# The fp4 stage's last group worked tile by tile, and the transfers of the blocked preparation issued by three engines

## The chip, the cores and the metric

One Trainium2 chip, eight cores. Cores 0 to 3 hold one sequence of 1024 tokens, cores 4 to 7 the other; the four cores of a sequence do the same work up to the last attention, of which each keeps a quarter of the tokens. No core waits for another. The time is device microseconds of the slowest core; lower is better.

## The reference

Four pre-norm layers on x of shape (2, 1024, 128), each an attention and a feed-forward part. Two parts matter here. The first feed-forward part (fp4):

```python
def fp4_quant_dequant(x):
    xb = x.reshape(shape[:-1] + (shape[-1] // BLOCK, BLOCK))
    scale = jnp.max(jnp.abs(xb), axis=-1, keepdims=True) / 6.0
    scale = jnp.maximum(scale, jnp.float32(1e-12))
    xn = xb / scale
    idx = jnp.searchsorted(_MID, jnp.abs(xn))
    q = _GRID[idx] * jnp.sign(xn) * scale
    return q.reshape(shape)
gate = fp4_linear(x, w_gate)
y = fp4_linear(x, w_up)
h = jax.nn.silu(gate) * y
return fp4_linear(h, w_down)
```

with 352 hidden features and blocks of 16. And the attention of the third layer (blocked), 16 heads of 8, with a mask by blocks of 64 tokens:

```python
block_scores = jnp.einsum('bhid,bhjd->bhij', q_mean, k_mean) / np.sqrt(D)
block_mask = block_scores > THRESH
full_mask = full_mask | eye
scores = jnp.where(full_mask, scores, -jnp.inf)
```

## The kernel before, in words

The kernel is written engine by engine: each stage is a block, in which every engine has its own list of instructions, in the order written, and semaphores between them. A block ends when all engines have ended their lists; then all go on to the next block. There is no scheduler.

**The fp4 stage** (fp4_mlp, from L1395) takes the 1024 tokens in two groups (CHUNKS) of four tiles (TPC) of 128 tokens. For a group of the hidden activations h, VectorE runs scales and nine operations (fp4_value, k from 0 to 8, L1355 to L1380), each over the whole group, 128 x 1408; the ninth (L1380) multiplies by the block's scale and writes h. Then `tail(g)` on TensorE turns the group: three slices of features (tiles_h) by four tiles, 12 transposes into banks 4 to 6 (L1465). ScalarE's `copy_h` copies each bank of 128 x 512 to ht (L1516). TensorE then makes 12 products with the down weights into bank 7 (L1472), and VectorE's `add(g)` adds that bank to x (L1571). The tail of the first group lies beside the second group's quantising; the tail of the last lies beside nothing. After it the block ends (L1402) and the next layer norm starts (L179).

**The blocked preparation** (blocked_prepare, from L2137) makes queries and keys in two groups of 512 tokens. Each of the two is split in three bf16 parts (casts L2241 on ScalarE, rests L1654 on VectorE for the queries, on GpSimd for the keys), and SyncE stores the parts in DRAM (`store_rows`, L1630, three transfers for each of queries and keys and group) and, when all have landed (L1647), loads them back as the stacks of the first quad of heads (`load_quad`, L1640, four transfers for each). The masks: VectorE writes `far` (L2276), TensorE spreads it (L2188) for ScalarE to copy (L2224), and SyncE moves eight pieces of it into q_stack (`move_masks`, L2332). SyncE's order is: hot rows (L2338), stores of group 0, the eight mask transfers, stores of group 1, loads of the query stack, loads of the key stack, and waits at the end for hot_moved and masks_moved:

```python
            for g in range(CHUNKS):
                if g == CHUNKS - 1:
                    move_masks(0)
                for k in range(2):
                    sp.wait_ge(split[k], 5 * g + 5)
                    store_rows(sp, scratch, parts, written, k, g)
            load_rows(sp, scratch, (q_stack, k_stack), written, stacked, 0)
```

In the next block (blocked_attention, from L2354) TensorE's first product (L2551) waits for `stacked[0]`, which all eight loads count up, and SyncE goes on at once with the loads of the next quads. VectorE's first instruction there is the memset L2956.

Of the kernel before, what the change touches and what calls it, by code (L numbers as in the profile page):

```python
# [10 lines left out]
ALU = mybir.AluOpType  # L11
# [1383 lines left out]
def fp4_mlp(nc, c, w):  # L1395
# [6 lines left out]
    with ExitStack() as ctx:  # L1402
# [19 lines left out]
        h_turned, ht_ready, y_done, added = sem("h_turned"), sem("ht"), sem("y"), sem("added")  # L1422
        block = ctx.enter_context(nc.Block())
# [10 lines left out]
        def _(pe):  # L1434
# [23 lines left out]

            def tail(g):

                pe.wait_ge(step, (of_h + g + 1) * FP4_STEPS)
                wait_from(pe, ht_ready, tiles_h * g)
                for f in range(tiles_h):
                    for j in range(TPC):
                        mm = pe.transpose(c.bank(4 + f)[0:width[f], j * P:(j + 1) * P],  # L1465
                                          h[g % 2][:, j, f * P:f * P + width[f]], c.ident[:, :])
                    mm.then_inc(h_turned, 1)
                wait_from(pe, added, g)
                pe.wait_ge(ht_ready, tiles_h * (g + 1))
                for j in range(TPC):  # L1470
                    for f in range(tiles_h):
                        mm = pe.matmul(c.bank(7)[:, j * P:(j + 1) * P], ht[0:width[f], f, j * P:(j + 1) * P],  # L1472
                                       down[0:width[f], f, :], start=(f == 0), stop=(f == tiles_h - 1))
                mm.then_inc(y_done, 1)
# [6 lines left out]
            tail(CHUNKS - 1)  # L1481

        @block.scalar
        def _(act):
# [32 lines left out]

            def gates(g):
                for j in range(TPC):
                    t = g * TPC + j  # L1520
                    act.wait_ge(gate_done, t + 1)
                    wait_from(act, h_ready, t - 1)
                    act.activation(gated[t % 2][:, :], c.bank(t % 2)[:, 0:hidden], ACT.Silu).then_inc(gate_act, 1)
# [22 lines left out]
            copy_h(CHUNKS - 1)  # L1546

        @block.vector
        def _(dve):
# [9 lines left out]
            def quantise(n, between=lambda k: None):  # L1559
# [3 lines left out]
                for k in range(FP4_VALUES):  # L1563
                    fp4_value(dve, k, src, blocks, bufs, step, signs, shifted, n * FP4_STEPS, n)
                    if k in pauses:
                        between(pauses.index(k))
# [20 lines left out]
            for g in range(CHUNKS):  # L1587
# [4 lines left out]
                else:  # L1592
                    quantise(of_h + g)
                if g:
                    add(g - 1)
            add(CHUNKS - 1)
# [540 lines left out]
def blocked_prepare(nc, c, w, consts, q_stack, k_stack, v, diag, hot, mask_t, mask_q, tables, stacked, ut):  # L2137
# [8 lines left out]
    with ExitStack() as ctx:  # L2146
# [21 lines left out]

        @block.tensor
# [44 lines left out]
        def _(act):  # L2214
# [49 lines left out]
            copy_masks(0)  # L2264

# [45 lines left out]

        @block.gpsimd
        def _(pool):
            ones = v[:, 0:NARROW * TPB * BVDH].rearrange("p (n d) -> p n d", d=BVDH)
            pool.memset(ones[:, :, BVDH - 1:BVDH], 1.0)
            for g in range(CHUNKS):
                part = parts[1][g % 2]
                take_rest(pool, rest[1][:, :], full[1][:, :], part[:, 0, :], split[1], 5 * g + 1)
                take_rest(pool, rest[1][:, :], rest[1][:, :], part[:, 1, :], split[1], 5 * g + 3)

        @block.sync
        def _(sp):
            def mask_rows(h):
                return slice(64 * h + MASK_AT, 64 * h + MASK_AT + MASK_ROWS)

            def move_masks(b):

                sp.wait_ge(mask_step, 3 * b + 2)
                for h in range(2):
                    for slot in range(4):  # L2330
                        first = 64 * h + NBLK * slot
                        sp.dma_start(q_stack[mask_rows(h), b * HEADS // 2 + slot:(b + 1) * HEADS // 2:4, :],  # L2332
                                     far[first:first + MASK_ROWS, :, :].rearrange("p (f b) i -> p f (b i)", f=2)
                                     ).then_inc(masks_moved, 16)

# [5 lines left out]
            for g in range(CHUNKS):  # L2341
                if g == CHUNKS - 1:
                    move_masks(0)
# [3 lines left out]
            load_rows(sp, scratch, (q_stack, k_stack), written, stacked, 0)  # L2347
# [949 lines left out]
```

## Time and profile before

| | us |
|---|---|
| time, median of 3 runs | 937.41 (934.77 to 937.66) |
| the profiled execution, its own time | 942.42 |
| its span, slowest core (core 4) | 940.6 |
| spans of the eight cores | 923.8 to 940.6 |
| mean granted TensorE clock, slowest core | 0.835 |
| busy: TensorE / VectorE / ScalarE / GpSimd | 720.8 / 619.0 / 479.1 / 110.9 |

The profile is of core 4. The fp4 stage's last group ends at about 114 us, the blocked preparation lies between 475 and 508 us. Times of rows are microseconds from the span's start; a row "x12" merges that many records of one line that follow each other, and its duration is that from the first's start to the last's end. PEclk is the granted TensorE clock, 0.50 for 1.2 GHz and 1.00 for 2.4 GHz. SPq rows are the issues of transfers on SyncE's queue, not the transfers.

### The profile page before, as it was taken

How to read it: one execution, taken by the hardware profiler on the slowest of the kernel's cores; microseconds unless marked ns; L12 is line 12 of the kernel's file. 1: busy time of each engine (PE TensorE's matmuls, PEld its weight loads, DVE VectorE, ACT ScalarE, POOL GpSimd, SP SyncE). 2: the span in 40 equal slices, each digit the busy share in tenths (PEclk: the TensorE clock that was granted, in tenths of full speed). 3: DMA queues.
4: the chain of work that ended last, by engine and by line, in shares of the span. 5: the costliest groups of instructions: out<-in, count | busy, mean ns of one | idle time of the engine just before them, and what ended most of it. 6: DMA issues, size and time to landing. Idle time of an engine off the chain costs nothing. (4 is left out here: it accounts for less than half of the span.)

```text
span 940.6 us, 18057 instructions; the slowest of 8 cores (923.8 to 940.6 us)
## 1 busy us (share of the span) xinstructions
PE 720.8 (77%) x7182; PEld 448.2 (48%) x7188; DVE 619.0 (66%) x1275; ACT 479.1 (51%) x879; POOL 110.9 (12%) x164
## 2 busy tenths in 40 slices
PE   5746577799999972999762589899997856757858
PEld 2623534555555542788640134454443544622438
DVE  4879664566666656798853898777882137248637
ACT  3455353566666632232261289787888613132642
POOL 0000010011111100322020010201102003000013
PEclk9857688699999995699975599999999966577979
DMA  2000010000000004000047100000000002036000
GB/s 66 1 1 1 22 42 1 2 1 1 1 2 2 1 1 145 1 1 1 9 136 183 36 1 1 2 3 2 3 2 2 3 14 80 20 110 193 2 2 7
DMA packets 21009, 25.95 MB, mean 28 GB/s; under 512 B 3243, under 2 KB 16573, under 8 KB 20798
## 3 DMA queue, kind: packets, MB, share of 16 engines
q1 hardware_dynamic: 20926, 24.79, 9.2%
q8 instruction: 58, 0.95, 0.4%
q14 instruction: 25, 0.20, 0.1%
HBM read 18.76 MB, written 5.24 MB: 26 GB/s over the span
## 5 line engine op out<-in xcount | busy, mean ns | idle before, releaser
L2858 DVE TENSOR_REDUCE blm_tops<-psum 128x16 f32<-128x1024 f32 x128 | 150.5, 1218 | 29.5 <-PE psum L2551 29.0
L2708 ACT ACTIVATE blm_e<-psum 128x512 f32<-128x512 f32 x256 | 136.2, 618 | 6.6 <-PE psum L2575 4.9
L1177 ACT ACTIVATE wide_e<-psum,wide_minus_top 128x1024 f32<-128x1024 f32 x64 | 71.7, 1120 | 58.3 <-DVE wide_minus_top L1263 58.3
L1263 DVE TENSOR_REDUCE wide_minus_top<-psum 128x1 f32<-128x1024 f32 x64 | 75.4, 1220 | 23.2 <-PE psum L1035 23.2
L1268 DVE COPY wide_et<-psum 128x512 f32<-128x512 f32 x64 | 44.2, 691 | 46.5 <-PE psum L1053 46.5
L2551 PE MATMUL psum<-blk_k_stack,blk_q_stack 64*128 64x512 bf16 x256 | 55.1, 427 | 25.3 <-DMA blk_k_stack<-rows_blk 12.9
L2590 PE MATMUL psum<-blm_e,blk_v 128*32 128x256 f32 x1024 | 70.8, 395 | 0.3 <-ACT blm_e L2708 0.3
L2575 PE MATMUL psum<-blk_q_stack,blk_k_stack 64*128 64x256 bf16 x512 | 56.7, 285 | 16.8 <-ACT blk_ut L2727 11.1
L1053 PEld LDWEIGHTS psum<-identity,wide_e 64*128 64x128 f32 x1024 | 42.8, 147 | 32.0 <-issue 29.8
L1071 PE MATMUL psum<-wide_et,wide_v 128*64 128x512 f32 x224 | 55.3, 614 | 0.4
L273 PE MATMUL psum<-identity,x_norm 128*128 128x128 f32 x50 | 14.8, 449 | 51.4 <-DVE x_norm L208 51.4
L453 ACT ACTIVATE moe_gated<-psum,moe_w 128x512 f32<-128x512 f32 x34 | 23.4, 689 | 57.3 <-PE psum L54 57.3
L46 POOL TENSOR_TENSOR moe_w_part<-moe_w,moe_w_part 128x256 fp32r<-128x256 f32 x33 | 23.9, 728 | 220.9 <-DVE moe_w_part L41 220.9
L1053 PE MATMUL psum<-identity,wide_e 64*128 64x64 f32 x1024 | 49.5, 237 | 0.2
L2575 PEld LDWEIGHTS psum<-blk_q_stack,blk_k_stack 64*128 64x128 bf16 x512 | 19.3, 96 | 63.6 <-ACT blm_e L2708 33.1
L1035 PE MATMUL psum<-wide_k_high,wide_q_high 64*128 64x512 f32 x128 | 36.1, 527 | 14.9 <-ACT wide_e L1177 11.2
L414 PE MATMUL psum<-moe_w,moe_prod 128*128 128x128 f32 x336 | 46.5, 280 | 0.7 <-issue 0.4
L414 PEld LDWEIGHTS psum<-moe_w,moe_prod 128*128 128x128 f32 x336 | 45.1, 196 | 3.7 <-issue 1.0
L52 PE MATMUL psum<-moe_x_part,moe_w_part 128*128 128x512 f32 (+1 forms) x100 | 42.6, 426 | 4.6 <-DVE moe_w_part L41 4.3
L2727 ACT COPY blk_ut<-psum 128x512 f32<-128x512 f32 x64 | 38.7, 605 | 13.4 <-PE psum L2590 12.8
L1182 ACT COPY wide_et<-psum 128x512 f32<-128x512 f32 x64 | 37.6, 588 | 10.3 <-PE psum L1053 9.5
L2590 PEld LDWEIGHTS psum<-blm_e,blk_v 128*32 128x32 f32 x1024 | 27.2, 111 | 29.0 <-ACT blm_e L2708 12.0
(400 smaller groups left out, 1496.2 us busy)
## 6 DMA issues: line engine op xcount, KB each, us to landing
moe_w<-in_l1f_weights_dram SPq DMA_DIRECT2D x4, 774.0 KB, 8.9
moe_w<-in_l3f_weights_dram SPq DMA_DIRECT2D x4, 768.0 KB, 7.8
rows_blk<-blk_ut SPq DMA_DIRECT2D x4, 384.0 KB, 3.0
blk_l2a_consts<-in_l2a_consts_dram SPq DMA_DIRECT2D x1, 1089.0 KB, 5.0
rows_blk<-blk_ut SPq DMA_DIRECT2D x4, 256.0 KB, 3.2
blk_q_stack<-rows_blk SPq DMA_DIRECT2D x8, 128.0 KB, 2.8
blk_k_stack<-rows_blk SPq DMA_DIRECT2D x8, 128.0 KB, 2.8
rot_k_stack<-rows_rot SPq DMA_DIRECT2D x8, 128.0 KB, 2.9
```

Of the source, the lines that this page charges most:

```text
L52: pe.matmul(out, left_high, right_high, start=True, stop=False)
L414: mm = pe.matmul(y_ps[n % 2][:, j * P:(j + 1) * P], prod[n % (lag + 1)][:, j * P:(j + 1) * P], w[:, e, 2 * P:3 * P], start=True, stop=True)
L1053: mm = pe.transpose(turn_ps[j][:, k * dh:(k + 1) * dh], e[h][rows, k // TPC ^ swap, at:at + P], c.ident[rows, dh * j:dh * j + dh])
L1071: mm = pe.matmul(u_ps[dh * h:dh * h + dh, :], v[:, b * TPB + k, at:at + dh], et[half % 2][:, h, k, :], start=(k == 0), stop=(k == TPB - 1))
L1177: act.activation(e[h][:, :, :], score_ps(T, h), ACT.Exp, bias=minus_top[:, T, h:h + 1], accum_out=l[:, T, h:h + 1]).then_inc(exp_ready, 1)
L1263: dve.tensor_reduce(minus_top[:, T, h:h + 1], score_ps(T, h), AX.XY, ALU.max, negate=True).then_inc(top_ready, 1)
L1268: dve.tensor_copy(turned_to(T, h, 0), by_key_tile(turn_ps[0])).then_inc(et_dve, 1)
L2551: mm = pe.matmul(out[:, h, :], q_stack[rows_of(h), gp, t * P:(t + 1) * P], k_stack[rows_of(h), gp, lo:lo + BANK], start=True, stop=True)
L2575: mm = pe.matmul(out[h][:, at:at + 2 * P], k_stack[rows_of(h), gp, keys], q_stack[rows_of(h), gp, q], start=True, stop=inside)
L2590: mm = pe.matmul(av_ps[32 * j:32 * j + 32, h * 2 * P:(h + 1) * 2 * P], v_window(n, 2 * p + h, 4 * half + j), e[(16 * n + part) % 3][:, h, ...
L2708: act.activation(out, shared("exp", n, x, h), ACT.Exp, scale=SCALE).then_inc(exp_done, 1)
L2858: dve.tensor_reduce(tops[n % 2][:, 2 * p:2 * p + 2, t, lo // BLK:(lo + BANK) // BLK], src.rearrange("p h (b j) -> p h b j", j=BLK), AX.X, ...
```

## The change

In the fp4 stage the ninth operation of the last group is done as four of 128 x 352, one for each tile; each lets TensorE turn that tile (`last_tail`: three transposes, into bank 4 or 5 by turns), ScalarE copy it with two copies (`copy_last_h`, 128 x 2x128 and 96 x 128), and TensorE make its three down products (`down_tile`) into a bank of its own (0 to 3), with the turning of the next tile ahead of them. VectorE adds the four banks one by one. In the blocked preparation the eight mask transfers are issued by GpSimd, at the end of its list, and the four loads of the key stack by ScalarE, at the end of its list; the stores and the loads of the query stack stay with SyncE.

```diff
--- before.py
+++ after.py
@@ -1420,6 +1420,7 @@
             sem(x) for x in ("step", "signs", "turned", "copied", "shifted", "evens"))
         gate_done, up_done, gate_act, h_ready = sem("gate"), sem("up"), sem("gate_act"), sem("h")
         h_turned, ht_ready, y_done, added = sem("h_turned"), sem("ht"), sem("y"), sem("added")
+        tile_ready = sem("tile")
         block = ctx.enter_context(nc.Block())
 
         def job(n):
@@ -1455,6 +1456,28 @@
                     wait_from(pe, h_ready, t - 1)
                     pe.matmul(c.bank(2 + t % 2)[:, 0:hidden], c.xt[:, t * P:(t + 1) * P], wt[:, 1, 0:hidden],
                               start=True, stop=True).then_inc(up_done, 1)
+
+            def last_tail(g):
+
+                for j in range(TPC):
+                    pe.wait_ge(tile_ready, j + 1)
+                    if j >= 2:
+                        pe.wait_ge(ht_ready, tiles_h * g + 2 * (j - 1))
+                    for f in range(tiles_h):
+                        mm = pe.transpose(c.bank(4 + j % 2)[0:width[f], f * P:(f + 1) * P],
+                                          h[g % 2][:, j, f * P:f * P + width[f]], c.ident[:, :])
+                    mm.then_inc(h_turned, 1)
+                    if j:
+                        down_tile(g, j - 1)
+                down_tile(g, TPC - 1)
+
+            def down_tile(g, j):
+
+                pe.wait_ge(ht_ready, tiles_h * g + 2 * (j + 1))
+                for f in range(tiles_h):
+                    mm = pe.matmul(c.bank(j)[:, 0:P], ht[0:width[f], f, j * P:(j + 1) * P],
+                                   down[0:width[f], f, :], start=(f == 0), stop=(f == tiles_h - 1))
+                mm.then_inc(y_done, 1)
 
             def tail(g):
 
@@ -1478,7 +1501,7 @@
                 products(g)
                 if g:
                     tail(g - 1)
-            tail(CHUNKS - 1)
+            last_tail(CHUNKS - 1)
 
         @block.scalar
         def _(act):
@@ -1514,6 +1537,14 @@
                 for f in range(tiles_h):
                     act.wait_ge(h_turned, tiles_h * g + f + 1)
                     act.copy(ht[0:width[f], f, :], c.bank(4 + f)[0:width[f], :]).then_inc(ht_ready, 1)
+
+            def copy_last_h(g):
+                act.wait_ge(y_done, g)
+                for j in range(TPC):
+                    act.wait_ge(h_turned, tiles_h * g + j + 1)
+                    cols, bank = slice(j * P, (j + 1) * P), c.bank(4 + j % 2)
+                    act.copy(ht[:, 0:2, cols], bank[:, 0:2 * P].rearrange("p (f i) -> p f i", f=2)).then_inc(ht_ready, 1)
+                    act.copy(ht[0:width[2], 2, cols], bank[0:width[2], 2 * P:3 * P]).then_inc(ht_ready, 1)
 
             def gates(g):
                 for j in range(TPC):
@@ -1543,7 +1574,7 @@
                 shifts_of(of_h + g)
                 if g + 1 < CHUNKS:
                     gates(g + 1)
-            copy_h(CHUNKS - 1)
+            copy_last_h(CHUNKS - 1)
 
         @block.vector
         def _(dve):
@@ -1560,7 +1591,7 @@
                 src, blocks = job(n)
                 fp4_scales(dve, src, blocks, bufs, step, n * FP4_STEPS)
                 pauses = (3, 4, 5, 6)
-                for k in range(FP4_VALUES):
+                for k in range(FP4_VALUES - (n == of_h + CHUNKS - 1)):
                     fp4_value(dve, k, src, blocks, bufs, step, signs, shifted, n * FP4_STEPS, n)
                     if k in pauses:
                         between(pauses.index(k))
@@ -1591,9 +1622,19 @@
                     quantise(of_h + g, lambda k: product(g + 1, k))
                 else:
                     quantise(of_h + g)
+                    small = bufs["small"][:, 0:most].rearrange("p (j f) -> p j f", j=TPC)
+                    scale = bufs["scale"][:, 0, 0:most // 16].rearrange("p (j b) -> p j b", j=TPC)
+                    dve.wait_ge(step, (of_h + g + 1) * FP4_STEPS - 1)
+                    for j in range(TPC):
+                        dve.tensor_tensor(blocked(h[g % 2][:, j, :]), blocked(small[:, j, :]),
+                                          scale[:, j, :].unsqueeze(2).to_broadcast([P, hidden // 16, 16]),
+                                          ALU.mult).then_inc(tile_ready, 1)
                 if g:
                     add(g - 1)
-            add(CHUNKS - 1)
+            for j in range(TPC):
+                t = (CHUNKS - 1) * TPC + j
+                dve.wait_ge(y_done, CHUNKS - 1 + j + 1)
+                dve.tensor_tensor(c.x[:, t, :], c.x[:, t, :], c.bank(j)[:, 0:P], ALU.add)
 
 
 HEADS, DH = 16, 8
@@ -2165,6 +2206,12 @@
             sem("heads"), sem("mask_done"), sem("mask_step"), sem("spread"), sem("mask_copied"))
         masks_moved, hot_moved = sem("masks_moved"), sem("hot_moved")
         block = ctx.enter_context(nc.Block())
+
+        def load_first(eng, k):
+
+            for half in range(2):
+                eng.wait_ge(written[k][half], 16 * len(PRODUCT_RUNS))
+            load_quad(eng, scratch[k], (q_stack, k_stack)[k], stacked, k, 0)
 
         @block.tensor
         def _(pe):
@@ -2262,6 +2309,7 @@
                 cast(0, g, 2)
             cast(1, CHUNKS - 1, 2)
             copy_masks(0)
+            load_first(act, 1)
 
         @block.vector
         def _(dve):
@@ -2309,42 +2357,41 @@
                                   q_tok[:, :].rearrange("p (t h d) -> p t h d", t=TPC, h=HEADS), AX.X,
                                   ALU.add).then_inc(diag_step, 1)
 
+        def mask_rows(h):
+            return slice(64 * h + MASK_AT, 64 * h + MASK_AT + MASK_ROWS)
+
         @block.gpsimd
         def _(pool):
+            def move_masks(b):
+
+                pool.wait_ge(mask_step, 3 * b + 2)
+                for h in range(2):
+                    for slot in range(4):
+                        first = 64 * h + NBLK * slot
+                        pool.dma_start(q_stack[mask_rows(h), b * HEADS // 2 + slot:(b + 1) * HEADS // 2:4, :],
+                                       far[first:first + MASK_ROWS, :, :].rearrange("p (f b) i -> p f (b i)", f=2)
+                                       ).then_inc(masks_moved, 16)
+
             ones = v[:, 0:NARROW * TPB * BVDH].rearrange("p (n d) -> p n d", d=BVDH)
             pool.memset(ones[:, :, BVDH - 1:BVDH], 1.0)
             for g in range(CHUNKS):
                 part = parts[1][g % 2]
                 take_rest(pool, rest[1][:, :], full[1][:, :], part[:, 0, :], split[1], 5 * g + 1)
                 take_rest(pool, rest[1][:, :], rest[1][:, :], part[:, 1, :], split[1], 5 * g + 3)
+            move_masks(0)
 
         @block.sync
         def _(sp):
-            def mask_rows(h):
-                return slice(64 * h + MASK_AT, 64 * h + MASK_AT + MASK_ROWS)
-
-            def move_masks(b):
-
-                sp.wait_ge(mask_step, 3 * b + 2)
-                for h in range(2):
-                    for slot in range(4):
-                        first = 64 * h + NBLK * slot
-                        sp.dma_start(q_stack[mask_rows(h), b * HEADS // 2 + slot:(b + 1) * HEADS // 2:4, :],
-                                     far[first:first + MASK_ROWS, :, :].rearrange("p (f b) i -> p f (b i)", f=2)
-                                     ).then_inc(masks_moved, 16)
-
             sp.wait_ge(hot_ready, 1)
             for h in range(2):
                 sp.dma_start(k_stack[mask_rows(h), :, :],
                              hot[0:MASK_ROWS, 0:SEQ].rearrange("p (o i) -> p o i", o=1).to_broadcast([MASK_ROWS, PAIRS, SEQ])
                              ).then_inc(hot_moved, 16)
             for g in range(CHUNKS):
-                if g == CHUNKS - 1:
-                    move_masks(0)
                 for k in range(2):
                     sp.wait_ge(split[k], 5 * g + 5)
                     store_rows(sp, scratch, parts, written, k, g)
-            load_rows(sp, scratch, (q_stack, k_stack), written, stacked, 0)
+            load_first(sp, 0)
             sp.wait_ge(hot_moved, 32)
             sp.wait_ge(masks_moved, 16 * 8 * BATCH)
```

TensorE, end of the fp4 stage; fp_h are the activations of the group, fp_ht the turned ones, before:

```order
L1465 MATMUL psum<-identity,fp_h 128x128 x8
L1465 MATMUL psum<-identity,fp_h 96x128 x4
L1472 MATMUL psum<-fp_down,fp_ht 128x128 x12
L1402 UNCONDITIONAL_BRANCH
L266 UNCONDITIONAL_BRANCH
```

and with the change:

```order
L1467 MATMUL psum<-identity,fp_h 128x128 x2
L1467 MATMUL psum<-identity,fp_h 96x128
L1467 MATMUL psum<-identity,fp_h 128x128 x2
L1467 MATMUL psum<-identity,fp_h 96x128
L1478 MATMUL psum<-fp_down,fp_ht 128x128 x3
L1467 MATMUL psum<-identity,fp_h 128x128 x2
L1467 MATMUL psum<-identity,fp_h 96x128
L1478 MATMUL psum<-fp_down,fp_ht 128x128 x3
L1467 MATMUL psum<-identity,fp_h 128x128 x2
L1467 MATMUL psum<-identity,fp_h 96x128
L1478 MATMUL psum<-fp_down,fp_ht 128x128 x6
```

The same 12 transposes and 12 products now stand in turns: two tiles turned, then a tile's products and the next turning.

SyncE, blocked preparation, from the last store of group 0 to the block's end; rows_blk is the DRAM scratch, before:

```order
L1630 DMA rows_blk<-blk_ut 128x512
L2332 DMA blk_q_stack<-prep_blk_far 12x2x1024 x8
L1630 DMA rows_blk<-blk_ut 128x3x512
L1630 DMA rows_blk<-blk_ut 128x2x512
L1630 DMA rows_blk<-blk_ut 128x512
L1630 DMA rows_blk<-blk_ut 128x3x512
```

and with the change:

```order
L1671 DMA rows_blk<-blk_ut 128x512
L1671 DMA rows_blk<-blk_ut 128x3x512
L1671 DMA rows_blk<-blk_ut 128x2x512
L1671 DMA rows_blk<-blk_ut 128x512
L1671 DMA rows_blk<-blk_ut 128x3x512
```

Nothing stands between the stores of group 0 and those of group 1 any more. The eight transfers are GpSimd's, behind its last subtraction:

```order
L1695 TENSOR_TENSOR prep_blk_rest<-prep_blk_full,blk_ut 128x512
L1695 TENSOR_TENSOR prep_blk_rest<-prep_blk_rest,blk_ut 128x512
L2371 DMA blk_q_stack<-prep_blk_far 12x2x1024 x8
L2187 UNCONDITIONAL_BRANCH
L2816 UNCONDITIONAL_BRANCH
```

L2187 is the block's end, which they now stand ahead of on that engine.

## Rows read from the trace of the kernel before

**Rows 1.** The page's busy time: us, share of the span, instructions.
```profile
PE 720.8 (77%) x7182; PEld 448.2 (48%) x7188; DVE 619.0 (66%) x1275; ACT 479.1 (51%) x879; POOL 110.9 (12%) x164
```

**Rows 2.** Timeline, last group of the fp4 stage (start us, us, engine, line).
```profile
103.38 1.63 DVE L1380 TENSOR_TENSOR fp_h<-fp_small,fp_scale 128x1408 f32<-128x1408 bf16 x1
...
105.06 2.82 PE L1465 MATMUL psum<-identity,fp_h 128*128 128x128 f32 x12 [5.90 <-DVE fp_h L1380]
106.26 0.59 ACT L1516 COPY fp_ht<-psum 128x512 f32<-128x512 f32 x1 [8.35 <-PE psum L1465]
...
107.91 0.58 ACT L1516 COPY fp_ht<-psum 96x512 f32<-96x512 f32 x1 [0.27 <-PE psum L1465]
...
108.64 4.69 PE L1472 MATMUL psum<-fp_down,fp_ht 128*128 128x128 f32 x24 [0.76 <-ACT fp_ht L1516]
113.36 0.69 DVE L1571 TENSOR_TENSOR x_res<-x_res,psum 128x512 f32<-128x512 f32 x1 [7.76 <-PE psum L1472]
```

**Rows 3.** Stretches of 1 us: busy per engine, PEclk, DMA share, GB/s.
```profile
98.40:99.40 1.00, 0.76 (x5) 0.56 (x4) 1.00 (x2) 0.00 (x0) 0.00 (x0) 0.85 0.00 0
...
112.00:113.00 1.00, 1.00 (x9) 1.00 (x9) 0.00 (x0) 0.00 (x0) 0.00 (x0) 0.82 0.00 0
```

**Rows 4.** Timeline of TensorE, down products of the group before.
```profile
93.97 5.19 PE L1472 MATMUL psum<-fp_down,fp_ht 128*128 128x128 f32 x24 [0.67 <-ACT fp_ht L1516]
```

**Rows 5.** Groups by line and shape, ScalarE's copies and VectorE's operations.
```profile
L805 ACT COPY lin_tok<-psum 128x256 f32<-128x256 f32 x8 | 3.0, 369 | 5.3 <-PE psum L715 5.3
...
L809 ACT COPY lin_ot<-psum 128x128 f32<-128x128 f32 x8 | 2.1, 266 | 6.0 <-PE psum L743 6.0
...
L1556 DVE TENSOR_TENSOR fp_h<-psum,fp_gated 128x352 f32<-128x352 f32 x8 | 4.2, 522 | 1.2 <-PE psum L1456 0.9 <-ACT fp_gated L1523 0.3
...
L881 DVE TENSOR_TENSOR x_res<-x_res,psum 128x128 f32<-128x128 f32 x8 | 2.2, 281 | 1.8 <-PE psum L749 1.7
```

**Rows 6.** Timeline, end of the blocked preparation to the next block.
```profile
489.04 1.16 POOL L1654 TENSOR_TENSOR prep_blk_rest<-prep_blk_full,blk_ut 128x512 f32<-128x512 f32 x1 [2.28 <-ACT blk_ut L2241]
...
491.41 1.23 DVE L2276 TENSOR_SCALAR prep_blk_far<-prep_blk_masked 128x2048 bf16<-128x2048 f32 x1
491.83 1.82 POOL L1654 TENSOR_TENSOR prep_blk_rest<-prep_blk_rest,blk_ut 128x512 f32<-128x512 f32 x1 [1.63 <-ACT blk_ut L2241]
...
492.67 6.99 SPq L2332 DMA_DIRECT2D blk_q_stack<-prep_blk_far  x8
...
494.50 1.14 ACT L2241 CAST blk_ut<-prep_blk_rest 128x512 bf16<-128x512 f32 x2 [2.75 <-DVE prep_blk_rest L1654]
495.67 2.93 ACT L2224 CAST blk_mask_q<-psum 128x128 bf16<-128x128 f32 x16
...
499.71 4.10 SPq L1630 DMA_DIRECT2D rows_blk<-blk_ut  x6
...
506.46 1.71 SPq L1640 DMA_DIRECT2D blk_k_stack<-rows_blk  x4
...
508.86 0.48 DVE L2956 MEMSET blm_top<- 128x512 uint32 x1 [13.79 <-PEq L2146]
...
510.67 1.03 PE L2551 MATMUL psum<-blk_k_stack,blk_q_stack 64*128 64x512 bf16 x4 [12.88 <-DMA blk_k_stack<-rows_blk]
```

**Rows 7.** Stretches of the same place: busy, PEclk, DMA share, GB/s.
```profile
492.70:496.00 3.30, 1.03 (x8) 0.76 (x8) 2.37 (x4) 1.47 (x5) 0.95 (x1) 0.50 0.22 37
496.00:499.70 3.70, 1.22 (x8) 0.69 (x8) 0.00 (x0) 2.57 (x15) 0.00 (x0) 0.50 0.34 57
...
501.70:503.70 2.00, 0.00 (x0) 0.00 (x0) 0.00 (x0) 0.00 (x0) 0.00 (x0) 0.50 1.04 343
```

**Rows 8.** Waits of SyncE's queue, 470 to 520 us.
```profile
SPq L1647 <- DMA rows_blk<-blk_ut: 0.4, 1, 0.4
```

**Rows 9.** The six last stores, issue to landing.
```profile
DMA to landing us min/median/max: 2.8/3.2/3.5
```

**Rows 10.** POOL's largest tensor operation in the next block.
```profile
L2825 POOL TENSOR_TENSOR blm_sel<-blm_kept,blk_l2a_tables 128x1024 f32<-128x1024 f32 x3 | 5.9, 1957 | 1.0 <-ACT blm_kept L2732 1.0
```

## The prediction

> **What bounds the kernel now.** I read the page first. No engine is the bound all through: TensorE is busy for 77% of the span, but VectorE, ScalarE and TensorE take turns by stage [rows 1]. So the two places of the change have to be read in the timeline, and the question at each is which chain ends the block, since a block ends for all engines at once and nothing after it can start earlier. Whatever is taken from such a chain comes off the span in full; what is taken from work beside it is worth nothing.
>
> At the end of the fp4 stage the timeline shows one chain with nothing beside it [rows 2]: VectorE's last multiplication at 103.38, TensorE's transposes at 105.06, ScalarE's three copies from 106.26 to 108.49, TensorE's down products from 108.64 to 113.33, VectorE's addition from 113.36 to 114.05. Each engine waits for the one before, for the whole group.
>
> At the end of the blocked preparation the chain is one of transfers [rows 6]. The last parts of queries and keys are ready at 495.07 and 495.64 (two casts in 1.14 us from 494.50), but SyncE is issuing mask transfers until 499.66, and starts the stores at 499.71. Then come the loads: the key stack's are issued from 506.46 to 508.17, and VectorE enters the next block at 508.86. The first product of that block starts at 510.67, released by a load of the key stack. SyncE waited 0.4 us at L1647 for a store to land before these loads [rows 8], so the stores' landing is in the chain.
>
> **The fp4 part.** Removed: one multiplication of 128 x 1408, three copies of 128 x 512, one addition of 128 x 512. Added: four multiplications of 128 x 352, eight smaller copies, four additions of 128 x 128. TensorE's 12 transposes and 12 products (24 records) stay, in another order.
>
> From 103.38: an operation of 128 x 352 on VectorE takes 0.52 [rows 5], so the first tile is there at 103.90 and TensorE starts at 103.95, 1.11 earlier. A transpose is 2.82 / 12 = 0.235, a tile's three 0.705, so the first tile is turned at 104.65. ScalarE's first copy began 1.20 after the transposes, of which four were 0.94 [rows 2], so the hand-over is 0.26 and its copies start at 104.91. A copy of 128 x 256 is 0.369, of 128 x 128 0.266 [rows 5]: done at 105.55. The hand-over back was 0.15 (108.49 to 108.64), so the first down products start at 105.70; the second tile was turned by 105.36, and TensorE idles 0.34. From then on it has always a tile ready: left are 24 records of products and six transposes. A record at the low clock is 5.19 / 24 = 0.216 [rows 4]. That makes 5.19 + 1.41 = 6.60, to 112.30, if the clock stays at 1.2 GHz.
>
> It should not. PEclk is 0.82 in the stretch from 112 to 113 [rows 3]: it went from 1.2 to 2.4 GHz at about 112.36, 3.72 after the products began. In the group before, 0.85 from 98.4 to 99.4 means 98.70, 4.73 after their start at 93.97. Counted from 105.70 that is 109.42 or 110.43. I take the first: in the new order the gap ahead of the products is shorter than in either row. At 109.42 there are 2.88 of work left, which at twice the clock are 1.44, so TensorE ends at 110.86. Of the additions only the last is behind it, 0.28 [rows 5], and the stage ends at about 111.17. Before it was 114.05: **2.9 us saved**. Bounds: 1.5 if the clock doesn't rise (112.30 + 0.31), 3.8 if it rises 3.72 after TensorE's new start at 103.95. VectorE's three more instructions and the first group's addition lie beside TensorE's work, and so do ScalarE's copies after the first tile: 0.64 a tile against at least 2 us of TensorE's; if TensorE ran twice as fast throughout they would still fit.
>
> **The preparation part.** SyncE loses 8 mask transfers (6.99 us of issuing) and 4 loads (1.71 us). The stores can start when the query's last part is ready, at 495.1 instead of 499.71: 4.6 us earlier. The keys' stores follow 2 us later and find theirs ready. Stores and loads keep their distances, since the key loads waited for the landing, not for SyncE: a store lands 2.8 to 3.5 after its issue [rows 9]. ScalarE is done with the mask copies at 498.60 [rows 6], and waits for the stores until about 502, so its four issues cost nothing; I take SyncE's price for them (0.43 each), and nobody waits for ScalarE then. SyncE's query loads no longer stand ahead of the keys'.
>
> What comes off this: the mask transfers now move beside the stores. Their own work was 3.3 x 0.22 + 3.7 x 0.34 = 1.98 us of all 16 DMA engines, while the stores' stretch from 501.7 to 503.7 has a share of 1.04, so there the engines are full [rows 7]. Of eight transfers, issued by GpSimd from 493.65 on (the end of its last subtraction) some five fall into that stretch, and 5/8 x 1.98 = 1.2. Bounds are 0 and 2.0. So **3.4 us saved**, between 2.6 and 4.6. The Trainium skill (DMA: Bandwidth & Descriptors, Issuing engines are not separate DMA queues) says that issuing from several engines saves only the issuing time, usually small against the transfers. By it alone one would expect little here; the row says that issuing is the larger part in this place (6.99 us at a share of 0.3).
>
> GpSimd has issued no transfer in this trace, so its price per issue, X, has to be bounded. The nearest rows are SyncE's: 0.43 for a load, 6.99 / 8 = 0.87 for the same eight transfers [rows 6]. Above, GpSimd's largest tensor operation near by takes 1.96 [rows 10]. I take 0.87, as it is the same transfer. The masks are then issued at 493.65 + 6.96 = 500.6, have landed by 504.1 (3.5 at most), and the next block starts 0.69 later, as before (508.17 to 508.86): 504.8. The product would start at 510.67 - 3.4 = 507.3, so the cover is 2.5 us; it is gone from X = 1.18.
>
> VectorE can hold GpSimd up: its subtraction takes 1.16 alone, and 1.82 where it ran beside VectorE's L2276 [rows 6]. Behind it VectorE has little left, and is idle for 13.79 before 508.86, so from 495.07 on. The Trainium skill (SBUF — State Buffer, Who interferes with whom) says that a transfer issued by GpSimd stands still while VectorE runs such operations, since GpSimd cannot write the descriptors. By it the masks would be late only if L2276 lay beside them, and it ends at 492.64.
>
> **Sum.** 2.9 + 3.4 = 6.3 us. The profiled execution took 942.42, 5.0 above the median of the runs shown; against itself it comes to 936.1, against the median to 937.41 - 6.3 = **931.1**. All cores do this work, so the slowest gains as the others. A measurement of this kernel can tell some 0.3%, 2.8 us, from no change.
>
> **Rivals.**
> - *Half of it.* The clock stays low in the new order and the mask transfers hold up the stores by all their work: 1.5 + 2.6 = 4.1, so 933.3. For it: the order of TensorE is more broken than before. Against: its gaps are shorter.
> - *GpSimd is slow at issuing.* X between 1.4 and 2.3. At 1.96 the masks are issued at 509.3, landed at 512.8, and the block starts at 513.5, 2.8 later than the product does now: 2.9 - 2.8 = 0.1, so 937.3, no change. X = 1.6 gives 510.6, nothing gained nor lost in this part, and 934.5. For it: no row shows GpSimd issuing anything. Against: each transfer has only 12 partitions.
> - *Slower.* The same place decides: the block's end, and with it every engine, waits for masks_moved. If each of GpSimd's transfers is issued only when the one before has landed, it costs at least the 2.8 of a store's landing [rows 9]: 493.65 + 22.4 + 0.69 = 516.7, 6.0 after the product of before, less 2.9, so 3.1 slower and 940.5. It is slower by over 0.3% from X = 2.7 in this reckoning (without a landing behind the last). For it: a path not used so far. Against: SyncE's queue overlaps its issues with the landings (six stores in 4.10, each landing after 2.8 or more). The Trainium skill (DMA: Bandwidth & Descriptors, Anatomy of one DMA) gives 2.0 us plus the bytes at 436 GB/s for a transfer that GpSimd issues; one after the other that is an estimate of 2.1 each, 511.1 for the block's start and 934.9 for the kernel.
> - *The change doesn't do what it says.* The new order on TensorE and on the queues is as described, so this leaves only that some wait makes it void; the down products of tile j wait for two copies of that tile, and no engine is asked for anything behind it. I give it no chance of its own.
>
> **How the numbers follow.** Forecast (more than 4.3 us saved) 0.60; half 0.16; slow issuing 0.16; slower 0.08. So faster by over 0.3% 0.76, within 0.3% 0.16, slower 0.08. The range reaches down to both parts' best, 3.8 + 4.6 = 8.4, so 929.0, and a further 2 us, since the runs shown reach 2.6 below their median: 927. Up it takes in the half case and the lower half of slow issuing, to 937. Outside are the rest of that case, half of 0.16, and slower, 0.08.
>
> **What would show it.** In the new profile: TensorE's first transpose of the last fp4 group about 0.57 after VectorE's first small multiplication starts; TensorE at work with one gap of 0.3; PEclk above 0.5 before its end; VectorE's last addition about 7.8 us after that start, where it was 10.7. In the preparation: SyncE's stores right behind the casts; GpSimd's eight issues within 7 us; the key loads on ScalarE; the first product about 3.4 us nearer to the last casts (it was 15.0 after the end of them, 495.64). The prediction is wrong if that product's start follows GpSimd's last issue by a block's end instead of a load of the key stack, or if PEclk stays at 0.50 to the end of the fp4 stage.

## The result, and the profile after

After the change the kernel takes 934.73 us (median of 20 runs) against 938.07 for the kernel before beside it (20 runs). The ratio is 0.9951, with a 95% interval of 0.9936 to 0.9966: 4.6 us saved, between 3.2 and 6.0 (the two medians by themselves differ by 3.3). The profiled execution took 932.93, with a span of 931.1 on core 4.

That span is 9.5 below the one of before, more than the change brings: between the two places lie some 371 to 381 us of work that the change doesn't touch (from the layer norm to the last casts, on the cores of both profiles), 381.3 on core 4 before and 377.4 after. So I measure two short stretches on all eight cores of each profile and give the median: **the fp4 stretch**, from the start of VectorE's last multiplications to the first instruction of the next layer norm, and **the preparation stretch**, from the end of ScalarE's last two casts to the first product of the next block.

| | fp4 stretch, us (cores) | preparation stretch, us (cores) |
|---|---|---|
| before | 11.07 (10.98 to 11.25) | 15.05 (14.97 to 16.09) |
| after | 8.34 (8.31 to 8.48) | 12.62 (12.49 to 12.73) |
| forecast for after | 2.9 less | 3.4 less |

Measured were 2.7 and 2.4 less, together 5.2. Profiles taken later, of kernels that share one of these parts, gave 8.35 to 8.38 for the changed fp4 part, and for the preparation 15.1 to 15.5 before and 12.7 to 13.0 changed. Where spans of cores are compared below, the cores with a disturbed clock (mean granted clock under 0.84) are left out of every run.

The last fp4 group on core 4 after, in the timeline (first group) and in a later stretch of it (second):

```profile
99.75 1.83 DVE L1629 TENSOR_TENSOR fp_h<-fp_small,fp_scale 128x352 f32<-128x352 bf16 x4
100.33 1.54 PE L1467 MATMUL psum<-identity,fp_h 128*128 128x128 f32 x6 [4.67 <-DVE fp_h L1629]
101.32 0.37 ACT L1546 COPY fp_ht<-psum 128x256 f32<-128x256 f32 x1 [7.04 <-PE psum L1467]
...
101.90 1.65 PE L1478 MATMUL psum<-fp_down,fp_ht 128*128 128x128 f32 x6
...
103.34 0.85 PE L1467 MATMUL psum<-identity,fp_h 128*128 128x128 f32 x3
...
105.26 0.65 PE L1467 MATMUL psum<-identity,fp_h 128*128 128x128 f32 x3
...
105.75 1.72 PE L1478 MATMUL psum<-fp_down,fp_ht 128*128 128x128 f32 x12
...
106.22 0.26 ACT L1547 COPY fp_ht<-psum 96x128 f32<-96x128 f32 x1
...
107.51 0.29 DVE L1637 TENSOR_TENSOR x_res<-x_res,psum 128x128 f32<-128x128 f32 x1 [0.60 <-PE psum L1478]
```

It answers to [rows 2]. TensorE starts 0.58 after the first small multiplication, its products 2.15 after it, and the last addition ends at 8.05, where it was 10.67. The clock's rise stands in the windows (us, busy time and records of PE, PEld, DVE, ACT, POOL, then PEclk, DMA share, GB/s), which answer to [rows 3]:

```profile
104.70:105.70 1.00, 1.00 (x7) 1.00 (x7) 0.19 (x1) 0.06 (x1) 0.00 (x0) 0.56 0.00 0
105.70:106.70 1.00, 1.00 (x9) 0.86 (x8) 0.17 (x2) 0.53 (x2) 0.00 (x0) 1.00 0.00 0
```

0.56 in the first window puts the rise from 1.2 to 2.4 GHz at 105.58, 3.68 after the products began (3.59 to 3.93 on the eight cores; before it was 3.67 to 4.24).

The twelve products of the last two tiles stand in one row of 1.72, but a pause lies in it: ScalarE's last copy ends at 106.48, and in a narrower stretch of the timeline the last six products begin at 106.54:

```profile
106.54 0.93 PE L1478 MATMUL psum<-fp_down,fp_ht 128*128 128x128 f32 x6
```

The end of the preparation on the same core, which answers to [rows 6]:

```profile
481.26 1.23 DVE L2324 TENSOR_SCALAR prep_blk_far<-prep_blk_masked 128x2048 bf16<-128x2048 f32 x1
...
484.35 1.14 ACT L2288 CAST blk_ut<-prep_blk_rest 128x512 bf16<-128x512 f32 x2 [2.76 <-DVE prep_blk_rest L1695]
...
485.00 5.19 SPq L1671 DMA_DIRECT2D rows_blk<-blk_ut  x6
...
491.41 6.61 SPq L1681 DMA_DIRECT2D blk_q_stack<-rows_blk  x8
493.84 1.83 ACTq L1681 DMA_DIRECT2D blk_k_stack<-rows_blk  x4
496.28 0.48 DVE L3003 MEMSET blm_top<- 128x512 uint32 x1 [11.37 <-PEq L2187]
...
498.06 0.61 PE L2598 MATMUL psum<-blk_k_stack,blk_q_stack 64*128 64x512 bf16 x2 [10.43 <-DMA blk_k_stack<-rows_blk]
```

The stores start 0.49 before the last cast ends (before: 4.07 after it), which is 4.56 won. But from there to the key loads it is 493.84 - 485.00 = 8.84, where it was 506.46 - 499.71 = 6.75: 2.09 lost (medians of the eight cores 8.72 and 6.71, so 2.0). From the key loads to the product it is 4.22, as before (4.21). The answers on the stores' line (L1671) and, below, the mask transfers' line:

```profile
DMA to landing us min/median/max: 3.9/4.9/5.6
```

```profile
L2371 POOL DMA_DIRECT2D blk_q_stack<-prep_blk_far x8: 561/561/739, 483.4 to 487.5; - x8
...
DMA to landing us min/median/max: 2.3/4.1/4.5
```

GpSimd issues the eight in 4.65 us, 0.58 each, faster than SyncE did the same ones (6.99, 0.87 each), and all are out by 488.10. But a store now lands after 4.9 instead of 3.2 us (medians of the eight cores: 4.6 and 3.2).

### The profile page after: what moved, and what is told of

Read it like the earlier page. It is cut to its first block and busy times, and to the rows that moved or that the text cites. A ratio compares the mean times of both kernels' runs of the same rounds, so it can differ in the third digit from the quotient of the medians.

```text
span 931.1 us, 18074 instructions; the slowest of 8 cores (921.5 to 931.1 us)
## 1 busy us (share of the span) xinstructions
PE 718.8 (77%) x7188; PEld 445.1 (48%) x7188; DVE 619.2 (67%) x1281; ACT 479.4 (51%) x884; POOL 115.4 (12%) x172
## 5 line engine op out<-in xcount | busy, mean ns | idle before, releaser
L1035 PE MATMUL psum<-wide_k_high,wide_q_high 64*128 64x512 f32 x128 | 35.6, 519 | 15.1 <-ACT wide_e L1177 11.3
L2774 ACT COPY blk_ut<-psum 128x512 f32<-128x512 f32 x64 | 38.8, 606 | 12.7 <-PE psum L2637 12.4
```

## The experiments

The disputed term is the 2.09. **Theory A**: the mask transfers load the DMA engines while the stores need them; who issues them doesn't matter. **Theory B**: it comes from elsewhere (a wait on another path, an issue by a third engine, the work of other engines beside the stores). Diffs are against the changed kernel. Where only stretches are given, the kernel ran once or twice and its whole time tells nothing at this size.

**The two parts alone.** The first has the preparation of before (`load_rows` and `move_masks` back on SyncE), the second the fp4 stage of before:

```diff
-            move_masks(0)            # pool
-            load_first(act, 1)
-            load_first(sp, 0)
+            load_rows(sp, scratch, (q_stack, k_stack), written, stacked, 0)
```
```diff
-            last_tail(CHUNKS - 1)
+            tail(CHUNKS - 1)
-            copy_last_h(CHUNKS - 1)
+            copy_h(CHUNKS - 1)
```

> Only the fp4 part of the change. Two stretches are used in all runs, each the median of eight cores: the fp4 stretch, from the start of VectorE's last multiplication to the next layer norm's first instruction (11.07 us before, 8.34 changed), and the preparation stretch, from the end of ScalarE's last two casts to the first product of the next block (15.05 before, 12.62 changed). If the two parts are independent: 8.3 and 15.0 here, and the time is 2.7 us (0.3%) shorter than before. Rival, that the shorter fp4 stage is given back later (clock, loads of the next stage): the stretch is 8.3 but the time is within 0.1% of before.

> Only the preparation part of the change. If the parts are independent: fp4 stretch 11.1, preparation stretch 12.6, time 2.4 us (0.26%) shorter than before. Rival, that transfers issued by GpSimd cost something outside the stage (at the start or the end of the program): the stretch is 12.6, but the time is less than 1 us shorter.

Stretches: 8.35 and 15.47 for the fp4 part alone, 11.07 and 12.88 for the preparation alone. Each part works in its own place and not in the other. The timed ratios, 1.0014 (0.996 to 1.0067) and 0.9931 (0.9851 to 1.0012), are too wide to tell anything: on that chip the kernel before had a median of 951.57. The median span of a core over all runs is 931.3 before, 929.2 and 928.6, so 2.1 and 2.7 less, where 2.7 and 2.4 were expected.

**No mask transfers, and half of them.** GpSimd's call and the wait for it go; then the loop over h is cut to its first half (and the wait to 4):

```diff
-            move_masks(0)
-            sp.wait_ge(masks_moved, 16 * 8 * BATCH)
```
```diff
-                for h in range(2):
+                for h in range(1):
```

> The changed kernel without the eight mask transfers (the mask rows of the query stack stay zero, so nothing is masked). Theory A, that the masks' traffic beside the stores is what the preparation lost against the 4.6 us of the earlier start: the stores take 6.75 us from the first issue to the key loads, as before the change, instead of 8.84, and the preparation stretch is 12.6 - 2.1 = 10.5. Theory B, that the stores are slow for another reason (ScalarE's or TensorE's work beside them, an issue by a third engine, HBM): 8.8 and 12.6, as in the changed kernel.

> The changed kernel with four of the eight mask transfers (those of h = 0; the mask rows of the second half of the query stack stay zero, so the mask of those heads is left out). Theory A, the cost is proportional to the masks' traffic: preparation stretch half way between 12.62 (eight) and 10.70 (none), 11.5 to 11.8. Rival, a fixed cost of bringing a third issuer in: 12.4 or more.

Preparation stretches: 10.70 (10.22 to 11.25) and 12.02 (11.36 to 12.54). Without the masks, on core 4:

```profile
502.48 3.84 SPq L1671 DMA_DIRECT2D rows_blk<-blk_ut  x6
...
509.19 1.79 ACTq L1681 DMA_DIRECT2D blk_k_stack<-rows_blk  x4
```

```profile
DMA to landing us min/median/max: 2.6/3.2/3.7
```

The second fence is the landing of the stores. From stores to key loads it is 6.71, the 6.75 of before, and the landing is back at 3.2. So the 2.09 come from the mask transfers, and since each store lands earlier without them, from the DMA engines and not from a wait. Half of them cost 1.3 of 1.9, more than their share and than expected, with a wide spread. That who issues them doesn't matter isn't shown by a run: none issues all eight beside the stores from another engine. The traces of before and after bear it out, though, as their packets took as much of the DMA engines either way (below).

**Who issues what.** First the key loads back on SyncE; then, with the key loads on ScalarE, the masks back on SyncE ahead of the stores:

```diff
-            load_first(act, 1)
-            load_first(sp, 0)
+            for k in range(2):
+                load_first(sp, k)
```
```diff
-            move_masks(0)            # pool
+                if g == CHUNKS - 1:
+                    move_masks(sp, 0)
```

> The changed kernel with the key loads back on SyncE, behind the query loads; the masks stay with GpSimd. Theory A (the key loads wait for the stores' landing, whoever issues them): preparation stretch 12.6 to 12.9, as SyncE is done with the query loads about when the last store lands. Rival C, that the loads on ScalarE's own queue are part of the gain: 13.5 or more.

> The kernel before in the preparation but for the key loads, which ScalarE issues; the masks are SyncE's again, between the stores of the two groups. The fp4 part is the changed one. Theory A: preparation stretch 15.0 (no gain from this part of the change alone). Rival C: 14.3 or less, one load pass shorter.

Preparation stretches: 12.72 (12.20 to 13.05) and 15.13 (14.88 to 16.02). So moving the masks off SyncE is all of the gain, and the key loads on ScalarE bring nothing.

**TensorE waits for all four tiles.** In `last_tail`:

```diff
-                    pe.wait_ge(tile_ready, j + 1)
+                    pe.wait_ge(tile_ready, TPC)
```

> The changed kernel, but TensorE's tail of the last fp4 group waits for all four tiles at its start; VectorE, ScalarE and the order of TensorE are as changed. The fourth tile is there 1.83 after VectorE's start instead of 0.57 for the first, so TensorE starts 1.3 later. If TensorE's run after its start bounds the stage and its clock rises a fixed time after that start: fp4 stretch 8.34 + 1.3 = 9.6. Rival, that the clock's rise is tied to the earlier work (group 0's products): 9.0 or less, or more than 10.3 if it is missed.

The fp4 stretch was 9.09 (8.89 to 9.15), so 0.75 longer where TensorE starts 1.3 later, between the two expectations. On core 4, timeline and windows:

```profile
102.07 1.54 PE L1467 MATMUL psum<-identity,fp_h 128*128 128x128 f32 x6 [5.93 <-DVE fp_h L1629]
103.65 1.65 PE L1478 MATMUL psum<-fp_down,fp_ht 128*128 128x128 f32 x6
```

```profile
104.90:105.90 1.00, 1.00 (x6) 0.99 (x6) 0.29 (x1) 0.00 (x0) 0.00 (x0) 0.50 0.00 0
105.90:106.90 1.00, 1.00 (x10) 1.00 (x9) 0.11 (x1) 0.53 (x2) 0.00 (x0) 0.89 0.00 0
```

0.89 in the second window puts the rise at 106.12, only 2.47 after the products began (2.07 to 2.59 on the eight cores), and 4.05 after the transposes; in the changed kernel it was 3.68 and 5.25, before it was 3.72 and 7.3. Neither start ties it. Counted from VectorE's first small multiplication the rise came after 5.5 to 6.1 here and after 5.8 to 6.1 with the change, so TensorE's later start didn't put it off, as the rival has it. But before the change it came 8.9 to 9.5 after the large one, so that isn't a rule either. What ties it stays open.

**TensorE kept at work ahead of the last tail.** While VectorE quantises the last group, TensorE transposes the identity 29 times into a free bank:

```diff
+            for k, many in ((3, 8), (4, 8), (5, 5), (6, 5), (7, 3)):
+                pe.wait_ge(step, at + 4 + k)
+                for _ in range(many):
+                    pe.transpose(c.bank(6)[:, 0:P], c.ident[:, :], c.ident[:, :])
```

> The changed kernel with 29 more transposes of the identity on TensorE, into a bank that nobody reads, behind VectorE's operations of the last group (eight after the fourth and the fifth, five after the sixth and seventh, three after the eighth). If the low clock is what is left of the fp4 stage: PEclk stays at 1.00 from 96 us on, the first tile meets the high clock, and the fp4 stretch is then bound by VectorE's tiles and ScalarE's copies, 4.5 to 5.2 instead of 8.34; the time is 3.2 us (0.34%) shorter than the changed kernel's, so about 0.991 of before. Rival, that so few do not hold the clock up: 8.3, or up to 9.5 as the last ones stand in the way of the first tile.

The fp4 stretch was 6.26 on every core, 2.1 less than with the change. On core 5, windows and timeline:

```profile
96.00:98.00 2.00, 1.56 (x13) 1.20 (x12) 1.97 (x3) 0.00 (x0) 0.00 (x0) 1.00 0.00 0
98.00:100.00 2.00, 1.84 (x15) 1.53 (x16) 1.93 (x3) 0.00 (x0) 0.00 (x0) 1.00 0.00 0
100.00:102.00 2.00, 1.83 (x14) 1.15 (x12) 1.97 (x5) 0.15 (x1) 0.00 (x0) 1.00 0.00 0
```

```profile
101.21 0.98 PE L1467 MATMUL psum<-identity,fp_h 128*128 128x128 f32 x6
...
102.44 0.94 PE L1478 MATMUL psum<-fp_down,fp_ht 128*128 128x128 f32 x6 [0.24 <-ACT fp_ht L1552]
...
103.21 0.49 PE L1467 MATMUL psum<-identity,fp_h 128*128 128x128 f32 x3
...
104.21 0.49 PE L1467 MATMUL psum<-identity,fp_h 128*128 128x128 f32 x3
```

The clock is at 2.4 GHz throughout, and a record is nearly twice as fast: from one group of three transposes to the next lie nine records, 103.21 to 104.21, so 0.111 each; with the change, at 1.2 GHz, the same nine lie between 103.34 and 105.26, 0.213 each. That is 1.92 times. The stretch still came out above the 4.5 to 5.2 expected, since it isn't bound by VectorE's tiles and ScalarE's copies alone: 36 records at 0.111 are 4.0 us, the first starts at 0.58, TensorE waits for the copies of the first tile (about 0.5) and of the last (about 0.2), and VectorE's last addition and the block's end are another 0.6, which makes 5.9 of the 6.26.

Timed: 0.9956 (0.993 to 0.9983), a miss against 0.991 and no better than the change's 0.9951. The whole time doesn't show the 2.1 us.

**The keys' last stores on ScalarE**, the queries' on SyncE:

```diff
+            act.wait_ge(split[1], 5 * CHUNKS)
+            store_rows(act, scratch, parts, written, 1, CHUNKS - 1)
-                for k in range(2):
+                for k in range(2 if g < CHUNKS - 1 else 1):
```

> The changed kernel with the stores of the last group's keys issued by ScalarE, behind its last cast and ahead of its mask copies, instead of by SyncE behind the queries' stores. If the stretch of the stores is bound by the DMA engines (their share is 0.91 to 1.0 there): preparation stretch 12.3 to 12.7, the 2 us of earlier issuing give next to nothing. Rival, that SyncE's issuing is still what lasts (its last store took 1.29 to issue): 11.5 or less.

A miss: 13.67 (12.83 to 14.83), longer than with the change. On core 4:

```profile
486.44 1.75 SPq L1671 DMA_DIRECT2D rows_blk<-blk_ut  x3
486.96 3.15 ACTq L1671 DMA_DIRECT2D rows_blk<-blk_ut  x3
493.99 5.48 SPq L1681 DMA_DIRECT2D blk_q_stack<-rows_blk  x8
495.36 1.77 ACTq L1681 DMA_DIRECT2D blk_k_stack<-rows_blk  x4
```

Stores to key loads is 8.92, as good as the 8.84 of the change: bound by the DMA engines. But the two sets of stores share them and land together (median 6.1), so the query loads start only 7.06 after the casts' end, where it was 5.92 with the change, and then lie beside the key loads: from the key loads to the product it is 5.5 in the median of the cores, where it was 4.4.

**The masks earlier, and from three queues**: two each by SyncE and ScalarE ahead of the last casts, four by GpSimd (with a semaphore of their own):

```diff
+                    move_masks(act, 0, (2, 3), masks_moved)
+                    move_masks(sp, 0, (0, 1), masks_moved)
-            move_masks(0)
+            move_masks(pool, 0, (4, 5, 6, 7), masks_pool)
```

> The changed kernel with the eight mask transfers split: two issued by SyncE and two by ScalarE as soon as the masks are ready (both engines wait there for VectorE), four by GpSimd. Theory A: more of their traffic lies ahead of the stores' and half of it comes from the two other queues, so the preparation stretch is 0.5 to 1.2 shorter than the changed kernel's 12.62, 11.4 to 12.1. If it is the same 12.6, the time at which they are issued does not matter. If the issues by ScalarE delay its casts, counted from the end of the casts it shows no loss, but VectorE's last reduction stands further ahead of them.

The preparation stretch was 11.33 (10.89 to 11.69), better than Theory A's figures. On core 2:

```profile
478.13 1.23 DVE L2339 TENSOR_SCALAR prep_blk_far<-prep_blk_masked 128x2048 bf16<-128x2048 f32 x1
...
479.39 1.66 SPq L2219 DMA_DIRECT2D blk_q_stack<-prep_blk_far  x2
479.39 2.48 ACTq L2219 DMA_DIRECT2D blk_q_stack<-prep_blk_far  x2
480.32 2.41 POOL L2219 DMA_DIRECT2D blk_q_stack<-prep_blk_far  x4
480.51 0.68 DVE L1695 TENSOR_TENSOR prep_blk_rest<-prep_blk_rest,blk_ut 128x512 f32<-128x512 f32 x1
481.92 1.14 ACT L2301 CAST blk_ut<-prep_blk_rest 128x512 bf16<-128x512 f32 x2 [3.60 <-DVE prep_blk_rest L1695]
482.56 4.48 SPq L1671 DMA_DIRECT2D rows_blk<-blk_ut  x6
...
489.72 1.85 ACTq L1681 DMA_DIRECT2D blk_k_stack<-rows_blk  x4
```

The last mask is issued 0.17 after the stores begin (in the change 3.1 after), the stores land after 3.4, and stores to key loads is 7.16 here, 7.39 in the median of the cores: of the 2.0 some 0.7 are left.

But this stretch starts at the end of the casts, and they end later. ScalarE is issuing its two mask transfers until 481.87, so the casts start at 481.92, though VectorE's rest is ready at 481.19. From the start of VectorE's writing of `far` (L2339, in the change L2324) to the end of the casts it is 4.78 in the median, where it was 4.23, and from the same start to the product 16.10 (15.82 to 16.60), where it was 16.84 (16.72 to 16.99). So 0.7 us are gained and not 1.3.

**Both together, beside the change alone on the same chip:**

> The changed kernel with both extras that shortened a stretch: the 29 transposes that keep TensorE's clock up (fp4 stretch 6.26 where the changed kernel has 8.34) and the masks split over SyncE, ScalarE and GpSimd (preparation stretch 11.3 where it has 12.6 to 12.9). If both add up: 6.3 and 11.3, together 3.4 to 3.7 us less than the changed kernel and 8.5 less than before: ratio to before 0.991, and 0.996 of the changed kernel beside it. Rival, that a gain in one place is given back elsewhere: the stretches hold, but the ratio is no better than the changed kernel's.

> The changed kernel unaltered, on the same chip as the run beside it. Stretches 8.3 and 12.6 to 12.9; ratio to before 0.994 to 0.996.

Stretches: 6.26 and 11.48 for both, 8.36 and 12.88 for the change. Timed: 0.9933 (0.9906 to 0.9959), median 933.62, and 0.9948 (0.9922 to 0.9975), median 937.46, beside 941.01 for the kernel before. The median span of a core is 932.0 before, 927.6 with the change and 925.4 with both. So the version with both is 6.6 below the kernel before by the spans, where 8.5 was expected, and its ratio of 0.9933 falls short of the expected 0.991, which its interval just holds. Against the change the two intervals overlap, so the timed runs don't tell them apart; the stretches put it 3.5 ahead, the spans 2.2. Here too the casts end later: counted from the writing of `far` the preparation gains 0.8 (16.33 for 17.14), which with the 2.1 of the fp4 stretch makes 2.9.

## Why the prediction was right, and where not

The time came out at 4.6 saved against 6.3 forecast (the cores' spans give 4.4, the two stretches 5.2). The measured time lies in the range, but 6.3 is outside the interval of 3.2 to 6.0, and 4.6 is nearer to the half case (4.1) than to the forecast; the time alone can't tell the two apart, only the stretches do. Step by step:

- **TensorE's earlier start and the order tile by tile** were right: transposes at +0.58 (forecast +0.57), products at +2.15 (+2.32). The gap of 0.34 behind six transposes was 0.03: they took 1.54 and not 1.41, and the products began 0.17 earlier.
- **The clock's rise at 3.72 after the products** was met at 3.68, but as a rule it is wrong: with all tiles awaited it came at 2.47. That it held here is in part luck.
- **The rest of the work "at twice the clock", 1.44,** was right in the rate (1.92 times) and failed in what it left out. From the rise to TensorE's end it was 1.89, some 0.45 more. About 0.2 of it is a wait for ScalarE's copy of the last tile (106.48, the last six products from 106.54), which the prediction counted as covered even if TensorE ran twice as fast; another 0.16 is the time by which the last record outlasts the step to a next one (a row of three is 0.49, so one is 0.27, against 0.11). The earlier start makes up for a part: 2.7 for 2.9.
- **The stores' start, 4.6 earlier,** was met at 4.56, and that stores and key loads keep their distance was right but for the masks' load: 6.71 without them.
- **The mask transfers' load, "some five fall into that stretch", 1.2,** is the step that failed most: the term was 2.0 to 2.1, at its upper bound of 2.0, and the part's gain of 2.4 lies under its lower bound of 2.6. Two readings were too small. The 1.98 of [rows 7] ends at 499.70, with masks still under way; in the next 0.9 us, still at the masks' rate (59 GB/s, where the stores' stretch has 343), the DMA share was 0.39:

```profile
499.70:500.60 0.90, 0.00 (x0) 0.00 (x0) 0.00 (x0) 0.00 (x0) 0.00 (x0) 0.50 0.39 59
```

So the masks' work on SyncE's queue was at least 1.98 + 0.35 = 2.33. On GpSimd's queue (q0) it was about the same. Here are its packets, MB and share of the 16 engines on core 4 after, from 484 to 486 and from 484 to 492:

```profile
q0 software_dynamic: 64, 0.10, 30.5%
q0 software_dynamic: 256, 0.39, 30.7%
```

30.7% of 8 us is 2.46 us of all engines, and 30.5% of 2 us is 0.61 of them ahead of the stores' packets. The other 1.85 lie beside the stores: not five of eight transfers but three quarters of the work, and of a larger work. That is close to the 2.0 to 2.1 measured.
- **GpSimd's price of 0.87 per issue** was too high (0.58), on the harmless side: the block's start follows ScalarE's last key load (495.67, then 496.28), not masks_moved. So slow issuing and the slower rival, which both needed a price above 1.18, are out. Of the half case, the clock's side is out, and the masks' side happened in full.
- **VectorE's hold on GpSimd** wasn't put to the test: its L2324 (L2276 before) ended at 482.49, 0.96 before GpSimd's first issue.
- **ScalarE's four issues cost nothing**, and as shown they bring nothing.

The Trainium skill (DMA: Bandwidth & Descriptors, Issuing engines are not separate DMA queues) says that transfers from all issuers run on the same 16 engines, and that a second issuer saves the issuing time, usually small. The trace agrees on the shared engines, which took 2.09 back; the issuing saved wasn't small here but 4.56.

## What to carry to other kernels

Where a queue issues small transfers ahead of the one that the next block waits for, moving them to another issuer is worth their issuing time less what they take from the DMA engines beside the critical ones; read the DMA share of the stretch into which they will fall. Put them ahead of the critical transfers, where that share is low, but let engines issue them that have nothing critical to do: here the earlier issue took 1.3 us off the 2.0, and ScalarE's part in it delayed the casts by 0.55. Start a measured stretch ahead of everything that an edit moves, or such a delay stays out of it. In a chain that hops between engines in a group's tail, hand over tile by tile, and look whether TensorE comes into it at the low clock. A merged row's length over its count isn't the time of one record, as pauses lie in it; take it from start to start.

## What was not expected of the hardware

- A pair of weight load and matmul of 128x128 f32 gained 1.92 times from 1.2 to 2.4 GHz (0.213 to 0.111 us from start to start).
- The rise of the clock was tied neither to the start of the products (3.72, 3.68, 2.47 before it) nor to that of the transposes (7.3, 5.25, 4.05). With 29 spare transposes ahead TensorE was granted 2.4 GHz from the start, which took 2.1 us off this stretch.
- Eight transfers of 12 partitions took GpSimd 0.58 us each to issue, SyncE 0.87 and ScalarE 1.24 (two of them). Their packets took as much of the DMA engines on GpSimd's queue (2.46 us of all 16) as on SyncE's (at least 2.33).
- Two sets of stores issued side by side landed together and later (6.1 against 4.9), so that the first set, which the loads wait for first, lost.
